# A token loop on one core: frames cut into 64 and 11 nodes, results in two banks, node sums folded by accumulating DMAs

**Trace summary.** How to read it: one execution, slowest core, us unless ns; L and a number is a source line. 1 busy time by engine, 2 the same in 40 slices (tenths; PEclk the granted TensorE clock), 3 DMA queues, 4 the chain that set the end, 5 groups by cost and what they waited for, 6 DMA issues and landing times. The chain is left out here.

```text
span 1548.8 us, 63953 instructions
## 1 busy us (share of the span) xinstructions
PE 1488.9 (96%) x22603; PEld 1157.1 (75%) x22603; DVE 1392.2 (90%) x3311; ACT 1224.3 (79%) x2912; POOL 1332.9 (86%) x1309
## 2 busy tenths in 40 slices
PE   7499999999999999999999999999895999999998
PEld 7477777777777777777777777777784888888887
DVE  6389999999999999999999999999878999999998
ACT  3388888888888888888888888888345777877776
POOL 2289999999999999999999999999677888888887
PEclk9999999999999999999999999999986999999999
DMA  5300000000000000000000000001020000000001
GB/s 118 101 9 8 8 7 7 7 8 8 8 8 7 7 8 8 8 8 7 7 8 8 8 8 7 7 7 26 9 54 22 0 0 0 0 0 0 0 0 41
DMA packets 21671, 21.68 MB, mean 14 GB/s; under 512 B 12254, under 2 KB 19342, under 8 KB 21271
## 3 DMA queue, kind: packets, MB, share of 16 engines
q1 hardware_dynamic: 19482, 19.28, 4.7%
q0 software_dynamic: 1120, 1.44, 0.4%
q10 hardware_dynamic: 1044, 0.64, 0.2%
HBM read 14.43 MB, written 6.92 MB: 14 GB/s over the span
## 5 line engine op out<-in xcount | busy, mean ns | idle before, releaser
L727 DVE SCALAR_TENSOR_TENSOR y<-ps,negb,abar 128x375 f32<-128x375 f32 x820 | 459.0, 601 | 20.9 <-PE ps L622 2.1
L600 PE MATMUL ps<-AThi,y0hi 64*128 64x150 f16 (+1 forms) x4920 | 446.0, 218 | 4.1 <-POOL y0lo L678 3.9
L600 PE MATMUL ps<-ATlo,y0hi 64*128 64x150 f16 (+1 forms) x4920 | 446.1, 214 | 0.0
L600 PE MATMUL ps<-AThi,y0lo 64*128 64x150 f16 (+1 forms) x4920 | 445.8, 215 | 0.0
L678 POOL TENSOR_TENSOR y0lo<-y_whole,y0hi 128x384 f16<-128x384 f32 x410 | 375.8, 917 | 43.1 <-issue 14.9
L692 POOL TENSOR_TENSOR y<-y 128x370 f32<-128x370 f32 x410 | 400.9, 978 | 0.9 <-DVE y L727 0.8
L1307 POOL TENSOR_TENSOR rs<-var,expo 128x8 f32<-128x8 f32 x180 | 313.5, 1753 | 54.1 <-DVE var L1374 54.1
L648 ACT ACTIVATE y0hi<-ps 128x384 f16<-128x384 f32 x410 | 217.8, 531 | 149.5 <-PE ps L582 145.0
L622 PE MATMUL ps<-z_whole,W1s 128*128 128x375 f32 x820 | 313.6, 504 | 0.0
L657 ACT ACTIVATE z_whole<-ps 128x375 f32<-128x375 f32 x615 | 293.2, 535 | 0.8 <-PE ps L600 0.7
L734 DVE TENSOR_REDUCE pooledT<-y 128x380 f32 (+1 forms) x410 | 223.1, 545 | 51.7 <-POOL y L692 51.4
(11 more groups left out here) (190 smaller groups left out, 2476.4 us busy)
## 6 DMA issues: line engine op xcount, KB each, us to landing
z_static<-z_rows SPq DMA_DIRECT2D x410, 18.0 KB
xs<-in_x_v SPq DMA_DIRECT2D x5, 720.7 KB, 9.5
z_rows<-zp SPq DMA_DIRECT2D x10, 240.0 KB
h_rows<-h SPq DMA_DIRECT2D x16, 96.0 KB, 1.8
h2r<-h_rows SPq DMA_DIRECT2D x6, 256.0 KB, 2.6
out<-h2r SPq DMA_DIRECT2D x6, 256.0 KB, 2.3
z_rows<-zp POOLq DMA_DIRECT2D x5, 240.0 KB, 3.0
h<-in_txt SPq DMA_DIRECT2D x1, 512.0 KB, 4.7
```

The source lines that it names most:

```text
L600: last = nc.tensor.matmul(ps[:, Z1B + 2 * p + j, f0 * V:f0 * V + w], y[rows, par, p, t * C:(t + 1) * C], a[rows, BAND0[t]:BAND0[t] + w], s ...
L727: nc.vector.scalar_tensor_tensor(y1[:, par, 2 * p + i].rearrange("p f v -> p (f v)"), ps[:, Y1B[p][i], 0:GV], negb1[:, 0:1], abar[:].rearr ...
```

**Old kernel.**

| what | value |
|---|---|
| time, median of 3 runs | 1547.32 us (1545.96 to 1547.57) |
| span of the profiled execution | 1548.8 us |
| PE busy in the span | 1488.9 us (96%) |
| DVE busy | 1392.2 us (90%) |
| ACT busy | 1224.3 us (79%) |
| POOL busy | 1332.9 us (86%) |
| token loop, by the trace | about 72 to 1085 us |
| granted PE clock, 100 to 1080 us | 1.00 |

**Reference program.**

```python
def _layer(x, A, W, b, g, be, m, v, relu):      # V = 75 nodes, DIMS = [3, 128, 128, 64]
    x = jnp.einsum('btvc,co->btvo', x, W)
    x = jnp.einsum('uv,btvo->btuo', A, x)
    x = x + b
    x = (x - m) * (g * jax.lax.rsqrt(v + EPS)) + be
    if relu:
        x = jax.nn.relu(x)
    return x
x = _layer(x, A, W0, b0, g0, be0, m0, v0, relu=True)
x = _layer(x, A, W1, b1, g1, be1, m1, v1, relu=True)
x = _layer(x, A, W2, b2, g2, be2, m2, v2, relu=False)
return x.mean(axis=2)
...
h = h + _L0_attn_ref(_layernorm(h, axis=-1), ...)
h = h + _L0_ffn_ref(_layernorm(h, axis=-1), ...)      # 30 steps
```

**Change tried.**

- A frame is cut into 64 nodes, which fill a row half of the array with the columns of one frame (`main`), and 11 nodes. The 11s of up to three frames share a tile of 32 rows (`rest`), and four such tiles, one for each unit, stand side by side. `layer0`, the stored rows and the bands of A follow this order.
- All four units are mixed before any is taken out, in four PSUM banks. The four results of `layer1` go through two banks, 6 and 7, each used twice in an iteration.
- 75 nodes are padded to 76, so a unit has 380 columns, ordered by quarters of the nodes. GpSimd's addition of halves is gone. In its place GpSimd issues two DMAs in each iteration that add one half, then one quarter, onto another inside SBUF (4 units of 190 and then 95 float32 in each of 128 partitions). GpSimd waits for the first before it issues the second. VectorE then sums the last quarter in one instruction for four units instead of two.
- The buffer of weighed units holds the first two of one iteration and the late two of the one before, so one more pair of DMAs follows the loop.
- Setup writes the parts of `z_whole` in three ScalarE instructions instead of one.

The lines that the diff adds to the constants and the token loop (the lines it takes out stand in the kernel above):

```diff
...
+MAIN = HALF
+REST = V - MAIN
+TAIL = P // QUART
+ZMAIN = GF * P
+ZREST = QUART * HALF
+ZW = 2 * ZMAIN + ZREST
+ZHALF = ZMAIN + P
+VN = V + 1
+GN = GF * VN
+RESTW = 3 * VN
+REST_F0 = (0, GF - 3)
+BANDW = VN + 2 * RESTW
...
+        y0hi = sb("y0hi", [P, 2, 2, 2 * HC], F16)
+        y0lo = sb("y0lo", [P, 2, 2, 2 * HC], F16)
+        y0f = sb("y0_whole", [P, 2, HC])
+        z1hi = sb("z1hi", [P, 2, GN], F16)
+        z1lo = sb("z1lo", [P, 2, GN], F16)
+        z1f = sb("z1_whole", [P, GN])
+        z1late = sb("z1_whole_late", [P, 2, 2, GN])
+        y1 = sb("y1", [P, 2, QUART, GN])
...
+        Y1B = (6, 7, 6, 7)
         LAST = GROUPS - 1
+        N2, N4 = GN // 2, GN // 4
+        tick = sb("tick", [P, 2])
...
+                def layer0(g, par, call, loads):
+
+                    n = g * 2 + call
                     if late(n, 1):
                         pe.wait_ge(y0f_done, n)
                         pe.wait_ge(y0lo_by_dve, n)
+                    if call == 0:
                         pe.wait_ge(zst_loaded[par], loads * (2 * 16))
+                    for t in range(3):
                         for half in range(2):
                             rows = slice(HALF * half, HALF * half + HALF)
+                            if call == 0 and t == 0:
+                                c0 = ZMAIN * (1 - half)
+                            else:
+                                c0 = P * half + (3 * call + t - 1) * C
+                            last = nc.tensor.matmul(ps[:, Y0B + half, t * C:(t + 1) * C], zst[rows, par, c0:c0 + C], W0K[rows, :],
+                                                    start=True, stop=True, skip_group_check=True)
                     last.then_inc(y0_ready, 1)
 
+                def mix(it, par):
+
+                    def parts(call, col):
+                        cols = slice(col, col + C)
+                        return ((y0hi[:, par, call, cols], AThi), (y0hi[:, par, call, cols], ATlo), (y0lo[:, par, call, cols], AThi))
+
+                    def main(p, f):
+                        call, t = divmod(f + 1, 3)
+                        for n, (y, a) in enumerate(parts(call, p * HC + t * C)):
+                            for i in range(2):
+                                rows = slice(HALF * i, HALF * i + HALF)
+                                last = nc.tensor.matmul(ps[:, Z1B + 2 * p + i, 0:GN].rearrange("p (m f e) -> p f m e", m=4, f=GF)[:, f], y[rows], a[rows, 0:VN],
+                                                        start=False, stop=(f == GF - 1 and n == 2), skip_group_check=True)
+                        return last
+
+                    def rest(half):
+                        c0 = VN + half * RESTW
+                        for n, (y, a) in enumerate(parts(0, half * HC)):
+                            for q in range(QUART):
+                                rows = slice(TAIL * q, TAIL * q + TAIL)
+                                nc.tensor.matmul(ps[:, Z1B + q, 0:GN].rearrange("p (m f e) -> p f m e", m=4, f=GF)[:, REST_F0[half]:REST_F0[half] + 3], y[rows], a[rows, c0:c0 + RESTW],
+                                                 start=(half == 0 and n == 0), stop=False, skip_group_check=True, tile_position=(TAIL * q, 0))
+
+                    pe.wait_ge(y0lo_by_dve, it * 2 + 1)
+                    pe.wait_ge(y0lo_by_pool, it * 2 + 1)
+                    if late(it, 1):
+                        pe.wait_ge(z1f_done, it * 3)
+                    for half in range(2):
+                        rest(half)
+                    for p in range(2):
+                        for f in range(2):
+                            main(p, f)
+                    pe.wait_ge(y0lo_by_dve, it * 2 + 2)
+                    pe.wait_ge(y0lo_by_pool, it * 2 + 2)
+                    for p in range(2):
+                        for f in range(2, GF):
+                            last = main(p, f)
+                        last.then_inc(z1_ready, 1)
+
+                def layer1_split(it, u):
+
+                    pe.wait_ge(z1lo_done[u], it + 1)
+                    if late(it, 1):
+                        pe.wait_ge(y1_done[2 + u], it)
+                    o = ps[:, Y1B[u], 0:GN]
+                    nc.tensor.matmul(o, W1hi[:], z1hi[:, u, :], start=True, stop=False)
+                    nc.tensor.matmul(o, W1hi[:], z1lo[:, u, :], start=False, stop=False)
+                    nc.tensor.matmul(o, W1lo[:], z1hi[:, u, :], start=False, stop=True).then_inc(y1_ready[u], 1)
+
+                def layer1_late(it, par, i):
+
+                    pe.wait_ge(y1_done[i], it + 1)
+                    nc.tensor.matmul(ps[:, Y1B[2 + i], 0:GN], W1s[:], z1late[:, par, i, :],
+                                     start=True, stop=True).then_inc(y1_ready[2 + i], 1)
+
+                for call in range(2):
+                    layer0(0, 0, call, 1)
+
+                def body(it, par, pair):
+                    if more(it):
                         layer0(it + 1, 1 - par, 0, pair + 2)
+                    mix(it, par)
+                    if more(it):
                         layer0(it + 1, 1 - par, 1, pair + 2)
                     if late(it, 1):
+                        for i in range(2):
+                            layer1_late(it - 1, 1 - par, i)
+                    for u in range(2):
+                        layer1_split(it, u)
                 steps(pe, body)
+                pe.wait_ge(z1f_done, LAST * 3 + 3)
+                for i in range(2):
+                    layer1_late(LAST, 0, i)
 
             @block.scalar
             def _(act):
+                def y0_high(g, par, call):
+                    n = g * 2 + call
+                    act.wait_ge(y0_ready, n + 1)
+                    if late(g, 1):
+                        act.wait_ge(y0lo_by_pool, n - 1)
+                    nc.scalar.activation(y0hi[:, par, call, HC:2 * HC], ps[:, Y0B + 1, 0:HC], ACT.Relu).then_inc(y0hi_done, 1)
+                    nc.scalar.activation(y0hi[:, par, call, 0:HC], ps[:, Y0B, 0:HC], ACT.Relu).then_inc(y0hi_done, 1)
+                    nc.scalar.activation(y0f[:, call, :], ps[:, Y0B, 0:HC], ACT.Relu).then_inc(y0f_done, 1)
+
+                def z1_whole(o, u):
+                    nc.scalar.activation(o, ps[:, Z1B + u, 0:GN], ACT.Identity).then_inc(z1f_done, 1)
+
+                for call in range(2):
+                    y0_high(0, 0, call)
+
+                def body(it, par, pair):
+                    if more(it):
                         y0_high(it + 1, 1 - par, 0)
+                    act.wait_ge(z1_ready, it * 2 + 1)
+                    for u in range(2):
+                        nc.scalar.activation(z1hi[:, u, :], ps[:, Z1B + u, 0:GN], ACT.Identity).then_inc(z1hi_done, 1)
+                    z1_whole(z1f[:], 1)
+                    if more(it):
                         y0_high(it + 1, 1 - par, 1)
+                    act.wait_ge(z1_ready, it * 2 + 2)
+                    for i in range(2):
+                        z1_whole(z1late[:, par, i, :], 2 + i)
                 steps(act, body)
 
             @block.gpsimd
             def _(pool):
+                def y0_low(g, par, call):
+                    pool.wait_ge(y0f_done, g * 2 + call + 1)
+                    nc.gpsimd.tensor_tensor(y0lo[:, par, call, 0:HC], y0f[:, call, :], y0hi[:, par, call, 0:HC],
                                             ALU.subtract).then_inc(y0lo_by_pool, 1)
 
+                def z1_low(it):
+                    pool.wait_ge(z1f_done, it * 3 + 1)
+                    nc.gpsimd.tensor_tensor(z1lo[:, 1, :], z1f[:], z1hi[:, 1, :], ALU.subtract).then_inc(z1lo_done[1], 1)
+
+                def weighed(it):
+
+                    if not isinstance(it, int) or it <= LAST:
+                        pool.wait_ge(y1_done[1], it + 1)
+                    if late(it, 1):
+                        pool.wait_ge(y1_done[3], it)
+
+                def halve(it, par, times):
+
+                    u0, u1 = units(it)
+                    pool.dma_start(y1[:, par, u0:u1, N2:GN], y1[:, par, u0:u1, 0:N2], accum_op=ALU.add).then_inc(halved[par], 16)
+
+                def quarter(it, par, times):
+
+                    u0, u1 = units(it)
+                    pool.wait_ge(halved[par], times * 16)
+                    if not isinstance(it, int):
+                        nc.gpsimd.tensor_tensor(tick[:, par:par + 1], negb1[:], negb1[:], ALU.add)
+                    pool.dma_start(y1[:, par, u0:u1, N2 + N4:GN], y1[:, par, u0:u1, N2:N2 + N4], accum_op=ALU.add).then_inc(quartered[par], 16)
+
+                for call in range(2):
+                    y0_low(0, 0, call)
+
+                def body(it, par, pair):
+                    if late(it, 1):
+                        weighed(it - 1)
+                    if more(it):
                         y0_low(it + 1, 1 - par, 0)
                     if late(it, 1):
+                        halve(it - 1, 1 - par, pair + 1)
+                    z1_low(it)
+                    if more(it):
```

(155 more changed lines are left out.)

117 lines of the change are left out of this document (22 added, 95 removed).

**Outcome.** The edit cost 34.8% of the run time.

| kernel | us, median | against before |
|---|---|---|
| before | 1547.32 (1545.96 to 1547.57) | |
| changed | 2086.26 (2081.49 to 2088.31) | ratio 1.348 (1.345 to 1.350) |

The change costs 539 us, 2.6 us in each of the 205 iterations.

What follows compares the result with a forecast made beforehand. The prediction took GpSimd's chain of fold DMAs as the bound: 5.0 us an iteration, 0.15 over before, or 30 us in 205. With some 8 us behind the loop and 2 to 4 of setup: 1588 us, between 1495 and 1700.

Steps and rivals of the forecast that it cites:

- the direction: Whole kernel: slower than before, with a chance of 0.59, against 0.36 for faster and 0.05 for the same.
- The chain on GpSimd: GpSimd's loop: 3.5 us until the first fold lands, 0.6 of issue, 0.92 of low part; 5.0 us an iteration, 0.15 more.
- The second term: GpSimd's loop: issuing a fold DMA was put at some 0.6 us of the 5.0 us iteration.
- the first term: GpSimd's loop: the first fold of 380 KB, with an addition on the way, was estimated to land in 3.5 us.
- TensorE's path: TensorE's matmuls in one iteration: 0.40 us saved in the mix, 0.35 lost by two result banks, near 4.8 us in all.
- the mix saves 0.40 us: TensorE's mix: 3,648 columns instead of 4,500, so 1.73 us instead of 2.13, if four 32-row tiles really run together.
- two result banks lose 0.35: TensorE's layer 1: the second split unit starts 2.25 us after the late units began, where 1.9 would do.
- The sum: Whole kernel: slower at 1588 us, between 1495 and 1700, from a GpSimd iteration of 5.0 us plus costs outside the loop.
- a quick landing: Faster case: first fold lands within 3 us and most bank wait hides; 4.6 us an iteration, near 1500 us; faster 0.36.
- a fold of 4.2 us: Slower case on GpSimd: if the fold takes 4.2 us, the kernel's time ends near 1720 us.

**Why the prediction had the direction and missed the size.**

**The main cause.** The changed kernel takes 2086 us instead of 1547 because GpSimd waits for an accumulating DMA inside its own program. Each iteration it issues a fold of 380 KB, waits until it has landed, issues the second fold and makes one low part before it can issue the next: 5.45 + 1.26 + 0.86 = 7.57 us in one iteration of its timeline, 7.5 on average, against 4.94 us for an iteration before. With the additions done by GpSimd instead of DMAs the kernel took 1745 us, 341 less. With the first fold DMA kept, and the second fold and GpSimd's wait gone, it took 1753 us. With the same folds in longer rows the landing was a microsecond shorter, and so was the iteration.

**The chain on GpSimd** (forecast: 3.5 us of landing, 0.6 of issue, 0.92 of a low part, 5.0 in all, 0.15 more than an iteration before). The mechanism was right and one term carried most of the miss: the landing is 5.4 us. It had been estimated from a plain DMA of 256 KB that landed in 2.6 us, with an allowance of under a microsecond for size and addition together. Plain copies of the same 380 KB landed in 3.4 us, about all that I had put down with the addition, so the error is the addition in 512 short rows: with the same additions in 128 long rows it landed in 4.4 us and the kernel took 1878 us. Part of it is the second fold, issued 1.7 us ahead of the next first one: without it the landing was 4.8 us. The second term was also low, 1.26 us instead of 0.6: an accumulating fold occupied GpSimd for 1.29 to 1.66 us on average, a plain one for 0.77. By an estimate from these figures, 205 iterations make 400 us of the first term and 135 of the second, where the time came out 498 us over the forecast. An iteration before was also not 4.88 us, as the forecast had it, but 4.94 over the whole loop.

**TensorE's path** (forecast: the mix saves 0.40 us, two result banks lose 0.35, near 4.8 us in all). This step failed as well. Without any fold DMA an iteration was 5.9 us, not 4.8. The mix saved 0.27 us in the iteration shown (1.86 instead of 2.13). The stretch from the late products to the next iteration lost 1.0: it grew from 2.42 to 3.43 us. I had let the weighing begin as soon as the product was there, 0.85 us after the late units started, and the second split product 2.25 us after. They began 1.57 and 2.86 us after, because VectorE still had its low part and its sum to do in program order. Two result banks put into the kernel before, and nothing else, cost 192 us, and there the second split product began 2.77 us after the late units, instead of 1.84, again behind a low part of VectorE. That this is so near to the 198 us that stay without the fold DMAs is in part chance: the run without fold DMAs saves in the mix and pays for a longer sum and another order on VectorE, and these shares weren't all separated. Moving the sum ahead of the low part gave back 37 us.

**The sum.** Forecast were 1588 us, at most 1700, and 1720, beyond that range, for a fold of 4.2 us. Measured were 198 us over before without the fold DMAs, and another 341 with them. The limits behind the two do not add: they run side by side, and the longer one, 7.57 against 5.9 us, sets the iteration. For that reason it was also wrong to expect 1500 us from a quick landing: with plain copies, which land in 3.4 us, the kernel still took 1741 us, and with no fold DMA at all 1745. The direction was forecast by a margin of 0.15 us an iteration. The kernel comes out slower without any chain too, by a limit of TensorE and VectorE that the forecast had put below the time of before; so far the right direction was luck.

**What the profile of the changed kernel suggests at first sight.** Its longest waits are TensorE's 370 us for VectorE and GpSimd's 376 us for a DMA, and both look like the cause. TensorE's wait for VectorE remains without the DMAs, but at 161 us; the other 209 us went with them. In the timeline with the folds VectorE idles 2.39 us until the second fold lands, sums, and only then weighs what TensorE waits for:

```profile
507.85 0.55 DVE L798 TENSOR_REDUCE pooledT<-y 128x380 f32 x1 [2.39 <-DMA y<-y]
508.44 1.14 DVE L789 SCALAR_TENSOR_TENSOR y<-ps,negb,abar 128x380 f32<-128x380 f32 x2
...
509.20 0.32 PE L663 MATMUL ps<-z1hi,W1hi 128*128 128x380 f16 x1 [2.88 <-DVE y L789]
```

**The landing beside a known fit.** The Trainium skill, "DMA: Bandwidth & Descriptors", section "Anatomy of one DMA — SWDGE (gpsimd) path", gives a fit of 2.0 us plus the bytes at 436 GB/s. By the Trainium skill's fit 380 KB would take 2.9 us, an estimate. The plain copy here, with its issue, took 3.4 us, near to it; the accumulating fold took 5.4 us, so the fit does not hold for accumulation into 512 rows, and the measurement decides. The Trainium skill, "DMA: Bandwidth & Descriptors", section "Rules for kernel authors", asks that a DMA which reads what an earlier one wrote is issued only behind the earlier one's semaphore. This kernel keeps that rule, and it is the wait that makes the chain.

**Left open.** The new cut with four result banks wasn't tried: with two banks for layer 0 and four for the mix, all eight are taken. How much the lower granted clock (0.90 in the loop) adds to the 2086 us wasn't separated; GpSimd waited 28.7 us in all for ScalarE before its low parts, and the chain shows no other way for the clock to lengthen it. Nor was it tried to wait for the first fold later in GpSimd's order, an iteration after its issue. Why the addition costs a microsecond even in long rows wasn't looked into.

**What to carry to other kernels.**

An engine that waits in its own program for a DMA it has just issued turns the whole landing into a term of its loop: issue, landing, next issue and the work in between have to fit into one iteration, and an accumulating DMA is to be sized from an accumulating DMA. Before giving up a result bank, add up all that the consumer has to do in program order before it frees the bank, not only the eviction itself. Where two limits lie over each other, taking away the longer one shows only as much as the shorter leaves.

**What the runs showed of the hardware.**

- An accumulating DMA of 380 KB inside SBUF in 512 rows of 760 bytes landed in 5.4 us; as plain copies 3.4 us; with additions in 128 rows of 3040 bytes 4.4 us. Per pair of folds that was about 1051 packets with additions in short rows, 289 in long rows, and 175 as plain copies of the short rows (217,488, 60,560 and 37,104 in the queue, less 976 of the setup, by 206 pairs).
- An accumulating DMA of 380 KB in short rows with no second fold ahead of it landed in 4.8 us instead of 5.4, and its issue took 1.29 us instead of 1.66.
- Issuing an accumulating DMA occupied GpSimd for 1.29 and 1.66 us; the same rows plain for 0.77 and 0.78 us.
- GpSimd's subtraction of 384 columns was recorded with 917 ns before and 1341 ns on average beside the folds. One recorded with 1.42 us began at 504.65, and the instruction after it began at 505.51, 0.86 us later; one of 380 columns recorded with 1.95 us was followed 0.87 us later.
- Four 32-row tiles did run side by side. In the run without fold DMAs, at a granted clock of 1.00, a set of four matmuls of 228 columns began 0.105 us after the set before it, where one float16 matmul of 380 columns takes 0.16 us to the next (506.64 to 506.96 for two), which would make 0.10 us for 228 columns alone, by estimate. Thirty pairs of 76 columns followed each other every 0.037 us. The mix took 1.86 us and not the 1.73 forecast mostly because of a gap: the last set of 32-row tiles began at 502.72 and the first pair of 64-row tiles at 502.93, 0.1 us more than from set to set.
- After 2.9 us in which TensorE was almost idle (506.30 to 509.20) and 1.6 us of work, the changed kernel's granted clock was 0.50 from 510.90 to 513.90, and its sets of four matmuls followed each other every 0.20 us instead of 0.105.
